# A language-model tower's latent loop: when VectorE reads the first batch's closing products, and where its Newton steps stand

## What was changed

For the first batch, VectorE reads the products of norm, scaling, power and projection in its step after TensorE's, after the weighing of z, and no longer at the end of the same step. The Newton steps of both inverse roots move one loop step earlier, into the steps in which no scores are made. Operations, their number and their sizes stay; TensorE's, ScalarE's and GpSimd's lists stay.

```diff
-            MIDDLE = {"norm": 0, "root": 3, "spread": 20, "wide": 30, "scale": 30, "tanh": 31, "gate": 33, "square": 34,
-                      "power": 40, "power_root": 43, "result": 60, "pre": 60, "out_tanh": 60, "out": 63}
+            MIDDLE = {"norm": 0, "root": 2, "spread": 20, "wide": 30, "scale": 30, "tanh": 31, "gate": 33, "square": 34,
+                      "power": 40, "power_root": 42, "result": 60, "pre": 60, "out_tanh": 60, "out": 63}
...
                     if 1 <= n <= K:
                         weigh(n - 1)
                     for i, b, half in due(n - 1, "norm"):
-                        if b == 1:
-                            keep_norm(i, half, side(n - 1, b, half))
+                        keep_norm(i, half, side(n - 1, b, half)[:, 4 * half * (1 - b):])
                     for i, step in rooting(n - 1, "root"):
                         root_of_norm(i, *units[i], step)
                     for i, b, half in due(n - 1, "scale"):
-                        if b == 1:
-                            scale_h(i, half, side(n - 1, b, half))
+                        scale_h(i, half, side(n - 1, b, half))
                     for i, b, half in due(n - 1, "gate"):
                         gate(i, half)
                     for i, b, half in due(n - 1, "power"):
-                        if b == 1:
-                            keep_power(i, half, side(n - 1, b, half))
+                        keep_power(i, half, side(n - 1, b, half))
+                    for i, b, half in due(n - 1, "pre"):
+                        if b == 0:
+                            project(i, half, result_bank(n - 1, b, half))
                     for i, step in rooting(n - 1, "power_root"):
                         root_of_power(i, units[i][1], step)
...
                     if not needed_by(n):
                         low_piece(n - 1)
-                    for i, b, half in due(n, "norm"):
-                        if b == 0:
-                            keep_norm(i, half, side(n, b, half)[:, 4 * half:])
-                    for i, b, half in due(n, "power"):
-                        if b == 0:
-                            keep_power(i, half, side(n, b, half))
-                    for i, b, half in due(n, "scale"):
-                        if b == 0:
-                            scale_h(i, half, side(n, b, half))
                     for i, b, half in due(n, "pre"):
-                        project(i, half, result_bank(n, b, half))
+                        if b == 1:
+                            project(i, half, result_bank(n, b, half))
```

## What the kernel has to compute

```python
xn = _l2norm(x, d) * gamma_norm
q = (xn @ Wq_w + Wq_b).reshape(b, s, G, H, DQK)          # 8 groups x 16 heads x 128
...
qk = jnp.einsum('bsghd,blgd->bghsl', q, kc) * (1.0 / DQK ** 0.5)
att = jax.nn.softmax(qk, axis=-1)                        # over 100 latents
z = jnp.einsum('bghsl,blgd->bsghd', att, vc).reshape(b, s, G * H * DV)
zn = _l2norm(z, G * H * DV) * wz_g1
h1 = jax.nn.silu(zn @ wz_w1 + wz_b1)
h1n = _l2norm(h1, 2 * FF) * wz_g2
out = jax.nn.silu(h1n @ wz_w2 + wz_b2)
return h + out
```

## Baseline

| | |
|---|---|
| median of 3 runs | 2904.63 us (2897.43 to 2905.61) |
| profiled execution, its own time | 2895.82 us |
| its span | 2893.7 us |
| mean granted TensorE clock | 0.961 of full |
| TensorE matmuls busy | 2650.9 us (92%) |
| VectorE busy | 2281.6 us (79%) |
| GpSimd busy | 2068.7 us (71%) |
| ScalarE busy | 1784.6 us (62%) |

### One profiled run, no edit

How to read it: one execution, slowest core, us unless ns; L and a number is a source line. 1 busy time by engine, 2 the same in 40 slices (tenths; PEclk the granted TensorE clock), 3 DMA queues, 4 the chain that set the end, 5 groups by cost and what they waited for, 6 DMA issues and landing times.

```text
span 2893.7 us, 45591 instructions
## 1 busy us (share of the span) xinstructions
PE 2650.9 (92%) x14298; PEld 2153.1 (74%) x14298; DVE 2281.6 (79%) x3984; ACT 1784.6 (62%) x5008; POOL 2068.7 (71%) x1510
## 2 busy tenths in 40 slices
PE   4699796978999999779999999999999899899997
PEld 3476574867888888568888888888777787788876
DVE  4699897446667766568888888988788888888885
ACT  2598685436666666426666666666666566567662
POOL 7599784106777777528888888888777788688873
PEclk8799997989999999879999999999999999999998
DMA  2222220000000000101111111111111011111100
GB/s 87 63 73 75 63 63 30 1 30 1 1 1 1 1 1 1 63 17 37 48 37 48 34 40 44 37 47 48 34 36 35 34 48 37 40 49 36 49 20 8
DMA packets 46861, 102.46 MB, mean 35 GB/s; under 512 B 10788, under 2 KB 24992, under 8 KB 45984
## 3 DMA queue, kind: packets, MB, share of 16 engines
q1 hardware_dynamic: 45088, 96.40, 10.1%
q0 software_dynamic: 1536, 3.15, 0.4%
HBM read 79.84 MB, written 1.05 MB: 28 GB/s over the span
## 4 chain that ended last, share of the span: by engine, by line
PE 47%; DVE 6%; issue 2%; POOL 0%; ACT 0%; POOLq 0%; DVEq 0%; ACTq 0%
PE lat_ps_h L2339 18%; PE lat_ps_s L2292 8%; PE lat_ps_t L2321 8%; PE lat_ps_z L2351 7%; PE lat_ps_s L2308 4%; PE lat_ps_s L2299 2%; DVE lat_zsq L1982 1%; DVE lat_share L2002 1%; DVE latm_attT L1973 1%; DVE latm_top L1950 1%; DVE lat_wq_sum L1988 1%; DVE latm_inv L2022 0%; PE lat_ps_s L2393 0%; ACT latm_sc L2165 0%; POOL lat_zz L1918 0%
## 5 line engine op out<-in xcount | busy, mean ns | idle before, releaser
L2339 PE MATMUL lat_ps_h<-latm_attT,lat_share 125*128 125x512 f32 (+1 forms) x2472 | 747.4, 411 | 0.0
L1918 POOL TENSOR_TENSOR lat_zz<-lat_zz,lat_zsq 100x512 f32<-100x512 f32 x507 | 657.8, 1297 | 42.9 <-DVE lat_zsq L1982 23.8
L1905 POOL TENSOR_TENSOR latm_att<-latm_sc,latm_tot 128x500 f32<-128x500 f32 (+1 forms) x416 | 416.3, 1012 | 306.5 <-DVE latm_tot L1967 306.4
L2186 ACT CAST latm_attT<-lat_ps_t 125x512 fp32r<-125x512 f32 (+1 forms) x512 | 300.3, 587 | 486.2 <-PE lat_ps_t L2321 466.6
L2165 ACT ACTIVATE latm_sc<-lat_ps_s,latm_top 128x100 f32<-128x100 f32 x2048 | 564.7, 356 | 40.4 <-DVE latm_top L1950 40.0
L2339 PEld LDWEIGHTS lat_ps_h<-latm_attT,lat_share 125*128 125x128 f32 (+1 forms) x2472 | 437.4, 190 | 72.0
L1982 DVE SCALAR_TENSOR_TENSOR lat_zsq<-lat_ps_z,lat_linear,latm_attT 100x512 f32<-100x512 f32 x512 | 383.4, 749 | 117.6 <-PE lat_ps_z L2351 77.6
L1056 POOL TENSOR_SCALAR mha_probs<-mha_probs,mha_inv 128x1024 f32<-128x1024 f32 x128 | 364.3, 2847 | 112.7 <-DVE mha_inv L1277 112.7
L2292 PE MATMUL lat_ps_s<-lat_wk,lat_xr 128*128 128x500 f32 (+1 forms) x1248 | 355.0, 394 | 50.1 <-DVE lat_share L2002 23.1
L1973 DVE TENSOR_TENSOR latm_attT<-lat_ps_t,latm_attT 125x512 fp32r<-125x512 f32 (+1 forms) x512 | 348.9, 681 | 52.6 <-ACT latm_attT L2186 46.5
L2351 PE MATMUL lat_ps_z<-latm_attT,lat_forms 100*100 100x512 f32 x1024 | 356.7, 429 | 0.0
(11 more groups left out here) (391 smaller groups left out, 4671.4 us busy)
## 6 DMA issues: line engine op xcount, KB each, us to landing
lat_w_in<-in_w_fives SPq DMA_DIRECT2D x52, 640.0 KB, 4.2
lat_wq_in<-in_wq_fives SPq DMA_DIRECT2D x52, 320.0 KB, 2.9
ret_shared<-in_decay SPq DMA_DIRECT2D x16, 960.0 KB, 4.9
lat_share<-lat_share SPq DMA_DIRECT2D x200, 50.0 KB
ret_qk_head<-ret_qk_parts SPq DMA_DIRECT2D x256, 32.0 KB, 2.0
moe_w<-in_W SPq DMA_DIRECT2D x2, 1024.0 KB, 4.7
ret_xpos<-in_xpos_q SPq DMA_DIRECT2D x1, 1024.0 KB, 5.3
ret_xpos<-in_xpos_k SPq DMA_DIRECT2D x1, 1024.0 KB, 8.3
```

Source lines behind the costliest of these rows:

```text
L1905: nc.gpsimd.tensor_tensor(att[:, k % SLOTS].rearrange("p (j l) -> p j l", j=QH)[:, 0:n, 0:L], sc[:, u, 0:n * L].rearrange("p (j l) -> p j ...
L1918: nc.gpsimd.tensor_tensor(dst, dst, zsq[0:L, n % 2], ALU.add).then_inc(s["zz_added"], 1)
L2339: mm = e.matmul(ps_h[:, f, c, :], share[0:w, q % 2, w_part, cols], attT[0:w, n % 2, a_part], start=(n % NS in (0, QH) and (a_part, w_part) ...
```

## Measured

Run time went up by 0.68%.

The changed kernel took 2918.39 us, the median of four runs (2913.65 to 2928.11), beside 2901.03 us for the kernel before: ratio 1.0068, 95% interval 1.0043 to 1.0093. It is slower, by 12 to 27 us. The profiled execution of the changed kernel is the longest of its four. From the first to the last matmul of the keys' product, which both kernels make at the same loop steps, its trace counts 1527.3 us (1298.8 to 2826.1) and that of before 1503.8 us (1292.1 to 2795.9): +23.5 us, all in the part with the first batch's ending and none in the stretch ahead of it.

What follows compares the result with a forecast made beforehand. TensorE was taken as the busiest engine, the loop losing time only where it waits. Late reads +4.5, Newton steps -3.5 and scalings -0.3 made about +1 us on 2904.63: 2905 us, range 2894 to 2914.

Steps and rivals of the forecast that it cites:

- the price of a wait: First batch's ending: reads behind the z weighing make TensorE wait for norm, powers and results, together 3 to 6 us.
- The Newton steps: the wrong sign: First batch's ending: Newton operations one step earlier move TensorE's stall without ending it; 2 to 5 us won of 27.0.
- The strongest counter-case: Steps without scores: Newton operations fit wholly into VectorE's slack, most of 27.0 us waits goes, about 2890 us; faster 0.13.
- the steps without scores don't hide the Newton work: One step earlier VectorE has no scores to reduce, but another low half mostly follows and TensorE's next scores wait.
- the scalings are an exchange: Two scalings: waits of 2.2 us before scores and 2.4 before transposes become 2.13 us each before scores, 4.3 against 4.6.

## Afterwards

### Why the prediction was wrong

**The main cause.** The loss of 0.68% (0.43 to 0.93) comes mostly from the late reads, that is, from the reads of the first batch's closing products (norm, scaling, power, projection) that now stand behind the weighing of z in VectorE's list. With the late reads alone the kernel was 0.54% slower (0.39 to 0.69); with the Newton steps alone moved it was 0.13% slower (-0.03 to 0.30); with the reads still in the later step but ahead of the weighing it lost 0.29% (0.15 to 0.42). The traces, one execution each, divide it less sharply: from the first to the last matmul of the keys' product +23.5 us for the whole change, +14.3 us for the late reads alone, +10.1 us for the Newton steps alone, +6.5 us with the reads ahead of the weighing. And the loss comes mostly by TensorE's clock: with products of zeros filled into TensorE's waits, VectorE's reads just as late, the loss was 0.17% (0.01 to 0.32).

**The step that failed: the price of a wait.** The prediction charged the late reads with 3 to 6 us, the waits as they stand, and put nothing in for a lower TensorE clock behind them. The waits came out in that size: 1.03 us for the norm, 0.91 us for each power, 1.88 us for each result in place of 0.75, which is 5.1 us more, and 4.4 us in place of 4.6 us for the two scalings. But behind many of the waits TensorE ran at half clock for 3.41 us: twelve such stretches in the ending of the first batch against three before, nine more at 1.7 us each, 15 us, the greater part of the 23.5 us that the traces differ by. Seven of the twelve lie at or just behind a wait for a late read. The kernel before showed the sign of it: three of its own waits, of 2.1 to 2.2 us, were already followed by such a stretch, at a mean granted clock of 0.99 there.

The Trainium skill, "TensorE: Matmul & The Clock Gate", section "HAM oscillation — how this bites in real kernels", counts the penalty as the throttled time times (1 - 1.2/2.4), half of it. The trace agrees roughly: behind the first power's wait matmuls of 0.85, 0.63 and 0.60 us took 1.37, 1.05 and 1.05 us, 1.6 to 1.75 times as long, and behind the second power's the 0.85 us took 1.62 us.

**The Newton steps: the wrong sign.** The prediction expected that, one loop step earlier, the Newton operations would still hold up the operation behind them in VectorE's list, the low half of a share, for which TensorE's next scores wait, but 2 to 5 us less than before. TensorE's twelve waits in these steps, one for each, grew instead from 18.1 to 22.1 us in all. The reasoning that another low half follows in the steps without scores was right; that the Newton operations keep their length was not. All Newton operations together took 22.3 us of VectorE before and 33.6 us after, 1.9 and 2.8 us for each of the twelve steps. (The longest kind of them, L2018, took a mean of 1.195 us before, and not the 0.995 us that the prediction read; its sum doesn't use that figure.) The timeline suggests what they wait for, here in the changed kernel at 2146 to 2150 us, GpSimd (POOL) beside VectorE (DVE):

```profile
2145.80 1.30 POOL L1918 TENSOR_TENSOR lat_zz<-lat_zz,lat_zsq 100x512 f32<-100x512 f32 x1
...
2146.48 0.65 DVE L2020 TENSOR_TENSOR latm_newton<-latm_inv 128x8 f32<-128x8 f32 x1
2147.04 1.58 POOL L1880 TENSOR_TENSOR lat_wq<-lat_wq_in,lat_gamma_row 128x640 f32<-128x640 f32 x1
2147.16 1.48 DVE L2021 SCALAR_TENSOR_TENSOR latm_newton<-latm_newton,latm_sums 128x8 f32<-128x8 f32 x1
2148.55 1.30 POOL L1918 TENSOR_TENSOR lat_zz<-lat_zz,lat_zsq 100x512 f32<-100x512 f32 x1
2148.68 1.19 DVE L2022 SCALAR_TENSOR_TENSOR latm_inv<-latm_newton,latm_inv 128x8 f32<-128x8 f32 x1
```

Each Newton operation ends 0.02 to 0.03 us after the GpSimd operation that began before it, at 2147.13 behind 2147.10, 2148.64 behind 2148.62, 2149.87 behind 2149.85. Eight numbers a partition take 1.48 us here, begun while GpSimd is busy; begun between two GpSimd operations, as at 2136.74 us of the kernel before, the same line took 0.17 us. The Trainium skill, "GPSIMD Engine Reference", section "1. Specifications", says that GpSimd shares its SBUF interfaces with VectorE, in contention with VectorE instructions of two SBUF inputs; L2020 to L2022 are of that kind, and the trace agrees. In six of the twelve steps to which the Newton operations moved, GpSimd also scales the next query weights beside them (L1880, 1.58 us). No run took GpSimd's work away there, so this cause is read from the coincidence of the ends and not isolated.

**The strongest counter-case was on the wrong side.** The prediction saw the danger in Newton operations that fit into VectorE's slack and a time of 2890 us. With the Newton steps of the changed kernel placed behind the low half, the twelve waits before the scores did go, 22.1 us, but 16.5 us came back before the transposes, since the low part of the next weights then stood behind them; the loss was 0.26% (0.07 to 0.45). VectorE's slack in these steps didn't hold the Newton operations at either place. That run saves about as much of the 0.68% as the reads ahead of the weighing do; but it also touches the 18.1 us that the kernel before waited in its Newton steps already, so it doesn't measure what moving them cost.

**What was right.** That the steps without scores don't hide the Newton work, that the late reads cost some 5 us of waits and that the scalings are an exchange. The range ended 4 us below the median measured, and only 0.07 had been given to slower.

### What to carry to other kernels

Where TensorE is the bottleneck, price a new wait of about a microsecond with the clock that may fall behind it: look in the trace whether matmuls behind waits of that size run longer, and count that time too. Before a read is moved out of the way of an engine that waits, see what stands ahead of it at the new place: behind an operation that waits for the engine that needs the buffer back, the read becomes part of that engine's path; ahead of it, the reads of the norm and the powers cost TensorE no wait here. Small operations of VectorE were not small beside a busy GpSimd in this kernel (1.9 to 2.8 us a Newton step); before moving them, look at what GpSimd does in that step, too.

### Hardware behaviour that was not expected

At both powers of the changed kernel TensorE's wait is only 0.91 us, and half clock goes with it; behind the same power products without the wait the kernel before shows none. Ahead of the wait TensorE had made 16 products of one column each, 1.84 us, which count as busy in the profile. The wait alone can hardly be the reason: at the second power the clock record falls at 2472.02 us, and the wait lasts from 2471.99 to 2472.90 us; and at the first power a stretch remained when zeros had filled the wait down to 0.27 us. In the trace of the changed kernel waits of 1.2 to 1.4 us without such products ahead passed at full clock, and of its thirteen waits of 1.8 us and more eight were followed by half clock and five were not. What decides it is left open.

Zeros as weights and work that changes nothing kept the clock up: with 0.8 to 1.9 us of such products ahead of 23 of the waits the granted clock was 1.00 there, one half-clock stretch in place of twelve.
